# A fused cross-attention, Mamba and FFN layer: plain fp32 down products, eight late units on VectorE, and a split gate load

## What was changed

The down product uses plain fp32 matmuls for all 14 tiles; the split parts of its weights and of its input are no longer made. GpSimd dequantises 38 units in place of 44 before it starts on Mamba. The last eight units, down tiles 6 to 13, are dequantised by VectorE, two ahead of the FFN's groups and six inside them; their zeros and scales go to slots 1 and 2 and to six new ones, which SyncE loads once the last Mamba tile is gated. The FFN's silu takes one tanh in place of exp, ln, exp, and gate and up have semaphores of their own. TensorE runs 12 filler matmuls ahead of the FFN's transposes. The gate half of W_in is waited for in two parts, with w_x, w_dt and the bias loaded between them; SyncE holds the last down tiles back until these have landed, and loads two thirds of W_out before them. The loads of WO come behind those of the first eight units.

```diff
--- before.py
+++ after.py
@@ -35,9 +35,7 @@
 GI = 4
 ZC = 448
 
-SPLIT = (IT - 1) // GI * GI
-EARLY = 6
-LATE = 2
+LATE = 8
 FIRST = 8
 CONV = ((0, 1), (2, 3), (4, 5), (6,), (7,))
 SOFT = ((0, 2), (2, 4), (4, 8))
@@ -139,6 +137,7 @@
         ZB = D * 4
         homes = [at(r_at, "rows_a", [P, 2, D], I32), at(zs, "rows_b", [P, 2, D], I32),
                  at(q_at, "rows_c", [P, 2, KV * G * T], I32), at(q_at + ZB, "rows_d", [P, 2, KV * G * T], I32)]
+        homes += [at(vl_at + 2 * ZB * i, f"rows_late{i}", [P, 2, D], I32) for i in range(LATE - 2)]
 
         w_gate = at(k_at, "w_gate", [P, KD - 1, I])
         w_up = at(kl_at, "w_up", [P, KD - 1, I])
@@ -178,10 +177,6 @@
         f_sig = [ffn.put(f"f_sig{i}", [P, GI * T]) for i in range(2)]
         h_T = ffn.put("h_T", [P, IT, T])
         y_out = ffn.put("y_out", [P, D])
-
-        w_dnH = ffn.put("w_dnH", [P, SPLIT, D], F32R)
-        w_dnL = at(vh_at, "w_dnL", [P, SPLIT, D], F32R)
-        h_H, h_L = [at(o + last_row, f"h_{c}", [P, SPLIT, T], F32R) for c, o in (("H", k_at), ("L", kl_at))]
         assert ffn.at <= rows_at
 
         pairs = [pair(f"bank{i}") for i in range(4)]
@@ -274,8 +269,9 @@
         by_pool = len(units) - LATE
 
         slots = []
-        for h, turn in ((-1, (0, 1)), (0, (0, 1, 2)), (1, (0, 1, 2, 3)), (2, (1, 2, 3)), (3, (1, 2))):
-            slots += [turn[i % len(turn)] for i in range(owner.count(h))]
+        for h, turn in ((-1, (0, 1)), (0, (0, 1, 2)), (1, (0, 1, 2, 3)), (2, (1, 2, 3))):
+            slots += [turn[i % len(turn)] for i in range(owner[:by_pool].count(h))]
+        slots += [1, 2] + list(range(4, LATE + 2))
 
         def rows_landed(u):
 
@@ -382,10 +378,10 @@
             load_unit()
             load_unit()
             load(w_up3[:].bitcast(I32), A["up_w"][:, KD - 1, :], "wup_in")
+            while unit < FIRST:
+                load_unit()
             load(WO[0][:], A["wo"][:, 0:G, :], "wo_in0")
             load(WO[1][:], A["wo"][:, G:2 * G, :], "wo_in1")
-            while unit < FIRST:
-                load_unit()
 
             for h in range(KV):
                 sp_q.wait_ge(q["head_done"], h + 1)
@@ -394,18 +390,29 @@
                     for _ in range(3):
                         load_unit()
                     load(w_up[:, h, :].bitcast(I32), A["up_w"][:, h, :], "wup_in")
+                if h == KV - 1:
+                    sp_q.wait_ge(q["wing_in"], 16)
+                    sp_q.wait_ge(q["wing_late"], 16)
+                    sp_q.wait_ge(q["wx_in"], 48)
+                    for m in range(2):
+                        load(w_out[m][:], A["w_out"][:, 3 * m:3 * m + 3, :], "wout_in")
                 lo, hi = down_tiles(h)
                 load(w_dn[:, lo:min(hi, IT - 1), :].bitcast(I32), A["down_w"][:, lo:min(hi, IT - 1), :], "wdn_in")
                 if hi == IT:
                     load(w_dnx[:].bitcast(I32), A["down_w"][:, IT - 1:IT, :], "wdn_in")
-                while unit < len(units) and owner[unit] == h:
+                while unit < by_pool and owner[unit] == h:
                     load_unit()
                 if h + 2 < KV:
                     sp_q.wait_ge(*projected(h))
                     load(WO[h % 2][:], A["wo"][:, (h + 2) * G:(h + 3) * G, :], f"wo_in{h % 2}")
             sp_q.wait_ge(*projected(KV - 1))
-            for m in range(3):
-                load(w_out[m][:], A["w_out"][:, 3 * m:min(3 * m + 3, DT), :], "wout_in")
+            load(w_out[2][:], A["w_out"][:, 6:DT, :], "wout_in")
+            load_unit()
+            load_unit()
+            sp_q.wait_ge(q["y_filled"], DT)
+            sp_q.wait_ge(q["y2_ok"], DT)
+            while unit < len(units):
+                load_unit()
             sp_q.wait_ge(q["fin_ok"], 1)
             sp_q.dma_start(out, y_out[:]).then_inc(q["out_done"], 16)
             sp_q.wait_ge(q["out_done"], 16)
@@ -468,22 +475,6 @@
             half = slice(N // 2, N)
             pool.tensor_tensor(dBu[(DT - 2) % 3][:, half, :], dBu[(DT - 2) % 3][:, half, :], C_b[:, half, :],
                                ALU.mult).then_inc(q["yc_pool"], 1)
-
-            def down_low(i):
-
-                pool.wait_ge(q["wdn_high"], i + 1)
-                pool.tensor_tensor(w_dnL[:, i, :], w_dn[:, i, :], w_dnH[:, i, :].bitcast(F32),
-                                   ALU.subtract).then_inc(q["wdn_low"], 1)
-
-            for i in range(EARLY):
-                down_low(i)
-            for u in range(by_pool, len(units)):
-                if not scaled_by_dve(u):
-                    pool.wait_ge(q["deq_sub"], u + 1 - by_pool)
-                    w = piece(*units[u])
-                    pool.tensor_tensor(w, w, scales_at(u)[:, 0:ZC], ALU.mult).then_inc(q["deq_pool"], 1)
-            for i in range(EARLY, SPLIT):
-                down_low(i)
 
 
         @block.scalar
@@ -575,8 +566,9 @@
                     elif hd == KV - 1:
                         act.wait_ge(*scaled(max(u for u in range(len(units)) if slots[u] == 0)))
                         for dst, src, done in ((w_ing[0][:], A["w_in"][:, :, DI:DI * 3 // 2], "wing_in"),
-                                               (w_ing[1][:], A["w_in"][:, :, DI * 3 // 2:2 * DI], "wing_in"), (w_x[:], A["w_x"], "wx_in"),
-                                               (w_dt[0:R, :], A["w_dt"], "wx_in"), (w_dt[R:R + 1, :], A["dt_bias"], "wx_in")):
+                                               (w_x[:], A["w_x"], "wx_in"),
+                                               (w_dt[0:R, :], A["w_dt"], "wx_in"), (w_dt[R:R + 1, :], A["dt_bias"], "wx_in"),
+                                               (w_ing[1][:], A["w_in"][:, :, DI * 3 // 2:2 * DI], "wing_late")):
                             act.dma_start(dst, src).then_inc(q[done], 16)
                 for item in step_extra[s]:
                     if item[0] == "nm":
@@ -683,33 +675,16 @@
                 decays(i, 1)
                 if i == 2:
                     gate_sigmoid(1)
-            def down_high(i):
-
-                act.wait_ge(*scaled(units.index(("down", i, 0))))
-                act.activation(w_dnH[:, i, :], w_dn[:, i, :], ACT.Copy).then_inc(q["wdn_high"], 1)
-
-            dequantised = sum(u[0] == "down" for u in units[:len(units) - LATE])
-            act.wait_ge(q["yc_ok"], parts_before(DT - 1) + 2)
-            act.wait_ge(q["yc_pool"], 1)
-            for i in range(dequantised):
-                down_high(i)
-
             act.wait_ge(q["stat_ok"], 3)
             rstd(stats[:, 7:8], norm[:, 0:1], eps[:, 0:1]).then_inc(q["rstd_ok"], 1)
+            act.preload_act_table_set("exp_and_others")
             take_nT(2)
-            for i in range(dequantised, SPLIT):
-                down_high(i)
             for m in range(ffn_groups()):
                 n = min(GI, IT - GI * m) * T
-                act.wait_ge(q["gu_filled"], m + 1)
+                act.wait_ge(q["gate_filled"], m + 1)
                 if m >= 2:
                     act.wait_ge(q["h_part"], m - 1)
-                sigmoid(f_sig[m % 2][:, 0:n], banks[2 * (m % 2)][:, 0:n]).then_inc(q["fs_a"], 1)
-                if GI * m < SPLIT:
-
-                    act.wait_ge(q["h_part"], m + 1)
-                    g = slice(GI * m, GI * m + GI)
-                    act.activation(h_H[:, g, :], h_T[:, g, :], ACT.Copy).then_inc(q["h_high"], 1)
+                act.activation(f_sig[m % 2][:, 0:n], banks[2 * (m % 2)][:, 0:n], ACT.Tanh, scale=0.5).then_inc(q["fs_a"], 1)
 
 
         @block.vector
@@ -979,21 +954,19 @@
             chain(dve.tensor_tensor(x_res[:], banks[2][:, :], x_res[:], ALU.add))
             norm_rows(2)
             take_nT(2)
-            while unit < len(units):
-                zero_unit()
+            zero_unit()
+            zero_unit()
             for m in range(ffn_groups()):
                 n = min(GI, IT - GI * m) * T
                 dve.wait_ge(q["fs_a"], m + 1)
                 hs = h_T[:, GI * m:GI * m + n // T, :].rearrange("p i t -> p (i t)")
-                chain(dve.tensor_tensor(f_sig[m % 2][:, 0:n], banks[2 * (m % 2)][:, 0:n], f_sig[m % 2][:, 0:n], ALU.mult))
-                dve.tensor_tensor(hs, banks[2 * (m % 2) + 1][:, 0:n], f_sig[m % 2][:, 0:n],
-                                  ALU.mult).then_inc(q["h_part"], 1)
-                if GI * m < SPLIT:
-
-                    g = slice(GI * m, GI * m + GI)
-                    dve.wait_ge(q["h_high"], m + 1)
-                    dve.tensor_tensor(h_L[:, g, :], h_T[:, g, :], h_H[:, g, :].bitcast(F32),
-                                      ALU.subtract).then_inc(q["h_low"], 1)
+                chain(dve.scalar_tensor_tensor(f_sig[m % 2][:, 0:n], f_sig[m % 2][:, 0:n], 1.0, banks[2 * (m % 2)][:, 0:n],
+                                               ALU.add, ALU.mult))
+                for _ in range(2 if m < ffn_groups() - 1 else 0):
+                    zero_unit()
+                dve.wait_ge(q["up_filled"], m + 1)
```

(29 more changed lines are left out.)

## The computation

```python
x = x + xattn(layernorm(x), ctx)      # 16 heads of 96, 4 key heads, 2048 + 128 keys
x = x + mamba(layernorm(x))           # 1024 channels, 16 states, conv of 4 taps
x = x + ffn(layernorm(x))

# mamba
u, gate = split(h @ W_in.T)           # 2 x 1024
u = silu(causal_conv(u) + conv_b)
dt, B, C = rmsnorms(u @ Wx.T)         # 32, 16, 16
delta = softplus(dt @ Wdt.T + dt_bias)
state = exp(delta * A) * state + (delta * u) * B     # scan over 128 rows
y = (sum_n state * C + u * D_param) * silu(gate)
return y @ W_out.T

# ffn, 512 -> 1792 -> 512
w = (w_int - zeros) * scales          # gate, up and down
return (silu(h @ gate) * (h @ up)) @ down
```

## Baseline

| | before |
|---|---|
| median of 3 runs | 390.05 us (387.44 to 395.48) |
| profiled execution | 390.32 us |
| its span | 388.5 us |
| TensorE busy | 341.3 us (88%) |
| VectorE busy | 251.2 us (65%) |
| ScalarE busy | 197.1 us (51%) |
| GpSimd busy | 243.6 us (63%) |
| chain that ended last | PE 33%, POOL 25%, DMA 21%, DVE 9%, issue 7% |
| mean granted TensorE clock | 0.943 |

### One profiled run, no edit

The page is one execution under the profiler, slowest core; times in us unless marked ns, Lnnn a source line. Parts: engine busy times, 40 slices in busy tenths (PEclk is TensorE's granted clock), DMA queues, the critical chain, the costliest instruction groups (busy, mean ns, idle before and its releaser), DMA issues.

```text
span 388.5 us, 5638 instructions
## 1 busy us (share of the span) xinstructions
PE 341.3 (88%) x2041; PEld 293.5 (76%) x2041; DVE 251.2 (65%) x380; ACT 197.1 (51%) x467; POOL 243.6 (63%) x187
## 2 busy tenths in 40 slices
PE   3999999999899999999999988599364887949996
PEld 3898999999687777776766757589364676739994
DVE  3737546646798778778645546529976999674421
ACT  4343535353566754765676535255973567431330
POOL 0665377784054767797859952899988577493000
PEclk9999999999999999999999999779666799968999
DMA  7743412000594478769989879565347000000000
GB/s 257 221 120 105 138 56 65 4 0 2 155 275 124 130 197 294 162 169 260 300 289 278 233 236 387 143 162 204 65 100 269 3 1 0 2 0 2 0 2 27
DMA packets 25725, 52.79 MB, mean 136 GB/s; under 512 B 3009, under 2 KB 17473, under 8 KB 25186
## 3 DMA queue, kind: packets, MB, share of 16 engines
q1 hardware_dynamic: 23920, 47.84, 41.8%
q10 hardware_dynamic: 1778, 4.59, 3.2%
HBM read 52.16 MB, written 0.26 MB: 135 GB/s over the span
## 4 chain that ended last, share of the span: by engine, by line
PE 33%; POOL 25%; DMA 21%; DVE 9%; issue 7%; SPq 2%; ACT 2%; POOLq 0%; DVEq 0%; ACTq 0%
DMA rows_a<-in_gate_s 8%; PE bank L1290 7%; PE bank L1005 7%; PE bank L1007 7%; PE bank L1006 7%; DVE dBu L935 5%; DMA rows_b<-in_gate_s 5%; POOL w_up L450 4%; POOL w_up L455 4%; POOL w_dn L450 3%; DMA rows_b<-in_down_s 3%; DMA rows_d<-in_gate_s 3%; POOL w_dn L455 2%; SPq L338 2%; PE bank L1030 2%
## 5 line engine op out<-in xcount | busy, mean ns | idle before, releaser
L565 ACT ACTIVATE PH<-bank 128x512 fp32r<-128x512 f32 x68 | 40.7, 598 | 42.6 <-PE bank L1007 42.5
L861 DVE TENSOR_TENSOR PL<-bank,PH 128x512 fp32r<-128x512 f32 x68 | 46.4, 687 | 24.1 <-ACT bank L566 20.4
L792 DVE TENSOR_REDUCE part_max<-bank 128x2 f32<-128x512 f32 (+1 forms) x72 | 44.0, 654 | 3.5 <-PE bank L1041 3.3
L1256 PE MATMUL bank<-dBu,ident 128*128 128x128 f32 x256 | 36.6, 310 | 7.1 <-DVE dBu L941 7.0
L658 ACT ACTIVATE bank<-delta,a_par 128x127 f32<-128x127 f32 x112 | 33.1, 351 | 17.7 <-DVE dBu L935 17.7
L1256 PEld LDWEIGHTS bank<-dBu,ident 128*128 128x128 f32 x256 | 35.2, 223 | 8.5 <-DVE dBu L941 8.0
L566 ACT ACTIVATE bank<-bank 128x512 f32<-128x512 f32 x68 | 40.4, 594 | 0.0
L935 DVE TENSOR_TENSOR_SCAN dBu<-bank,dBu 128x1024 f32<-128x1024 f32 x14 | 31.3, 2272 | 5.7 <-POOL dBu L464 5.7
L432 POOL TENSOR_SCALAR HH<-c_raw 128x1024 fp32r<-128x1024 f32 x7 | 19.4, 2771 | 24.2 <-PE bank L1007 21.8
L464 POOL TENSOR_TENSOR dBu<-B_b,du 128x2048 f32<-128x2048 f32 x6 | 27.1, 4520 | 10.7 <-DVE dBu L941 10.7
L1005 PE MATMUL bank<-PH,VH 128*97 128x512 f32 x68 | 29.7, 437 | 0.0
(11 more groups left out here) (182 smaller groups left out, 879.9 us busy)
## 6 DMA issues: line engine op xcount, KB each, us to landing
c_raw<-in_ctx SPq DMA_DIRECT2D x8, 512.0 KB, 5.0
w_gate<-in_gate_w SPq DMA_DIRECT2D x4, 896.0 KB, 8.7
w_up<-in_up_w SPq DMA_DIRECT2D x4, 896.0 KB, 9.9
w_raw<-in_wq SPq DMA_DIRECT2D x4, 768.0 KB, 5.3
WO<-in_wo SPq DMA_DIRECT2D x4, 768.0 KB, 11.1
w_dn<-in_down_w SPq DMA_DIRECT2D x3, 768.0 KB, 11.7
w_inu<-in_w_in ACTq DMA_DIRECT2D x1, 2048.0 KB, 9.6
w_ing<-in_w_in ACTq DMA_DIRECT2D x2, 1024.0 KB, 17.5
```

What stands on the lines that cost most here:

```text
L565: act.activation(PH[s % NP][:], scores[s % 3][:, :], ACT.Exp, scale=SCALE)
L792: last = dve.tensor_reduce(part_max[:, 2 * m:2 * m + 2, j], bk[:, 0:2 * w].rearrange("p (g t) -> p g t", g=2), AX_X, ALU.max)
L861: dve.tensor_tensor(PL[s % NP][:], scores[s % 3][:, :], PH[s % NP][:].bitcast(F32), ALU.subtract).then_inc(q["pl_ok"], 1)
L1256: last = pe.matmul(banks[6 + i % 2][:, 0:T], ident[:], dBu[i % 3][:, m, :], start=False, stop=(m == N - 1))
```

## Forecast, written ahead of the run

Where Mamba begins, a load and GpSimd's stream were taken to bound the kernel. The terms summed as 4 + 8.5 + 2.5 + 3 - 2 = 16 us, from 390 to 374 us, range 367 to 382 us.

## Measured

New time over old: 0.9622, so faster.

The changed kernel took 372.33 us (median of 4 runs, 370.75 to 374.83), the kernel before 388.75 us in the same comparison (4 runs, 387.39 to 395.48): a ratio of 0.9622, 95% interval 0.9582 to 0.9661. The profiled execution took 374.83 us, the longest of the four, with a span of 373.0 us.

The account below looks back on a forecast made before the run.

Parts of the forecast that it names:

- 4 us from a sooner start of TensorE: Mamba's gate half: TensorE starts with half the load, nothing large competing with it, some 4 us sooner.
- 8.5 us from freeing GpSimd: Before Mamba's scan of tile 2: the wait of 5.65 us and about 3 us of VectorE's slower pace go, some 8.5 us.
- 2.5 us from the tail: Between Mamba's scan and the norm: 6.35 us of weight splitting on ScalarE no longer stand there, counted as 2.5 us.
- 3 us from the clock: FFN: the filler keeps the clock, so 192 matmuls take 21.4 us in place of 24.4, giving 3 us.
- 2 us for plain down tiles: FFN down product: plain tiles cost 0.87 us each against 0.70 split, giving 2 us back.
- VectorE's eight units fit beside the matmuls: FFN: VectorE's eight units fit beside the matmuls; no time of their own was counted.
- The way to a slower kernel that was named: Late units' zeros and scales make VectorE hold up every FFN group, gate's second half stalls TensorE: about 393 us; slower 0.02.

## Review

### Why it came out as it did

The main cause is GpSimd's stream. In the kernel before, GpSimd dequantised six down tiles ahead of its products for Mamba, from 258.5 to 290.5 us, and VectorE's scan of tile 2, the first whose products GpSimd makes, waited for them. With those six units alone given back to GpSimd, the changed kernel took 382.4 us, 1.6% under the kernel before; without them it took 372.3 and 371.2 us in two sets, 3.8 and 4.3% under it. So 2.2 to 2.7% of the time, 8.5 to 10.6 us, hangs on these units. Of the 6.2 us that are gained even with the units given back, the shorter way from Mamba to the FFN and the FFN itself are 3.8 us in the traces. The other 2.4 us are a sooner start of Mamba's scans that no run isolates. The place of the loads of WO was not tried by itself, and the start also differs between executions: in two of the changed kernel, GpSimd's last unit ended at 259.8 and at 252.5 us.

The forecast was 374 us, in a range of 367 to 382, and the measured 372.3 lies 1.7 us under it: 16 us less than 390 were forecast, and 16.4 less than the 388.75 of the same comparison were measured. That the sum came so near is in part luck, as one of its terms failed and the others, with the unexplained rest, made up for it:

- **4 us from a sooner start of TensorE, by loading the gate half in two parts: this step failed.** With the loads put back as before, and all else changed, the kernel took 370.3 us beside 371.2 with the new order; with the new order alone in the kernel before, 391.4 us, 0.7% slower than that kernel. The wait of 5.1 us was read from the trace rightly, but it was taken for a fixed cost of the old order. With GpSimd's six units gone and the old order kept, TensorE waited 1.9 us in one profiled execution and not at all in another. Where it waited, the products behind the wait ran at a fuller clock (1.00 granted from 246 to 256 us, against 0.83 with the new order), and the scan of tile 2 started only 0.6 us later than with the new order. Why the wait was shorter was not tried: the products ahead of it ended when they did before (242.4 and 242.2 us), the loads landed 3 us sooner, and SyncE had issued the loads ahead of them some 2.5 us sooner (w_up at 222.9 us, 225.4 before). In the kernel before, the chain that ended last ran through GpSimd's units and not through this wait; there a sooner TensorE alone made VectorE wait 13.8 us for GpSimd in place of 5.65. In the profiled execution of the changed kernel the first delta, which Mamba's scans start from, did come 2.5 us sooner, but with the old order and all else changed it came sooner too, by 1.4 and 5.7 us, so this cannot be put down to the order.
- **8.5 us from freeing GpSimd: right in its mechanism, a little too small.** It was worked out as the visible wait of 5.65 us and some 3 us of a quicker VectorE. In the profiled executions the way from the first delta to the scan of tile 2 fell from 36.1 to 26.8 us: by 5.65 us of waiting and 3.6 us of VectorE's pace. With the sooner delta the scan moved by 11.8 us. One reading behind the term was wrong: the scans of 2.24 us were taken for scans beside a quieter GpSimd, but GpSimd ran its products there, from 290.5 to 299.5 us. Those scans read their decays from PSUM; the scan with both inputs in SBUF is the one that went from 3.24 to 2.29 us.
- **2.5 us from the tail: 2.9.** The splitting of weights on ScalarE no longer stands between the last product with C and the norm: 10.88 us became 7.97.
- **3 us from the clock, less 2 us for plain down tiles: 2.7 less 1.9.** 192 products took 24.40 us and now 21.68; without the 12 filler matmuls they took 24.34 at a granted clock of 0.53 in their first stretch. The down tiles went from 10.10 to 12.04 us.
- **VectorE's eight units fit beside the matmuls: so they do.** The FFN's blocks on TensorE add up to its 37.3 us without a gap. The way to a slower kernel that was named, late zeros and scales, did not come about: TensorE did not stand at the gate's second half, and the first of the six late loads was issued at 327.1 us and its unit was dequantised at 337.7, behind the first group's tanh.

### What to carry to other kernels

Before counting a wait as a gain, ask whether the chain that ended last runs through it: of two waits that end at the same point, removing the one that ends first pays nothing while the other stands. Then ask whether it is the same in another execution: with one and the same order of loads, a wait measured 5.1 us in one kernel and 1.9 and 0 us in another. An engine that works through a queue of spare work must reach the work that others wait for in time: look at what stands ahead of it in its stream, not only at its busy share. And the idle time that a late engine leaves behind is a lower bound of what it costs, where it also slows the engine that waits: here a visible wait of 5.65 us went with 3.6 us of a slower VectorE.

### What the runs showed of the hardware

GpSimd and VectorE slowed each other, but not in all operations. A scan of 1,024 with decays and products both in SBUF took 3.24 us beside GpSimd's units and 2.29 us without them. A scan whose decays lie in PSUM took 2.23 to 2.28 us even while GpSimd ran a product of 4.53 us. On the other side, GpSimd's multiply of 512 columns took 1.27 us while VectorE stood idle or read one input from PSUM, and 2.1 to 3.2 us beside VectorE's work with both inputs in SBUF. The six units filled 32 us; at the pace of the first (3.3 us) they would have filled 20, by estimate. The Trainium skill, "SBUF — State Buffer", section "Who interferes with whom", says that a VectorE instruction with two inputs in SBUF contends with a GpSimd instruction that reads SBUF, and one with at most one such input, outside the two-port modes, does not. The traces agree, with these numbers.

The granted clock of TensorE was 0.53, about the lower of its two levels (1.2 of 2.4 GHz), in the 5 us that followed 2.8 us of idleness, and stayed at 1.00 where fillers ran. The Trainium skill, "TensorE: Matmul & The Clock Gate", Part 1, puts it so: "the default state is throttled, and activity releases the throttle"; the two windows above agree. The clock also is a part of what sets the changed kernel's two profiled executions apart in Mamba's head: the 64 products of u took 8.79 us in one, with a granted clock of 0.66 from 235 to 240 us, and 7.38 in the other, at 1.00. That is 1.4 of the 5.7 us between their scans of tile 2.

A load's issue is not free for the engine that issues it. ScalarE's five loads for Mamba took from 3.4 to 7.8 us to issue in these runs: 3.4 to 4.7 us in the five traces with the gate half in two parts, 5.2 to 7.8 in the three with both halves first; why is not shown. With 7.8 us, its part of the norm behind them began 3.6 us after VectorE had the statistics ready (235.52 against 231.88 us), with 3.4 us it began at once.
